# Conditioned linear attention, 16 batches: the low part of the normalised x made by GpSimd in place of VectorE

## What was changed

The low part of x for batches 2 to 15 is made by GpSimd (it made that of batch 1 already), with one semaphore for all of them. In GpSimd's queue the four subtractions of batch i+1 alternate with the four adds of the shift, ahead of the k_lo work; in VectorE's queue they are gone.

```diff
         def xlo_count(n, t):
-            return NT * (n - 2) + t + 1
+            return NT * (n - 1) + t + 1
...
             def turn_x(n, t):
...
-                if n == 1:
-                    sync.wait_ge(x1lo_ready, t + 1)
-                else:
-                    sync.wait_ge(xlo_ready, xlo_count(n, t))
+                sync.wait_ge(xlo_ready, xlo_count(n, t))
...
         # gpsimd
             def x_low(n, t):
                 pool.wait_ge(xhi_ready, NT * n + t + 1)
                 pool.wait_ge(xhat_ready, NT * n + t + 1)
-                nc.gpsimd.tensor_tensor(..., ALU.subtract).then_inc(x1lo_ready, 1)
+                nc.gpsimd.tensor_tensor(..., ALU.subtract).then_inc(xlo_ready, 1)
...
             def first_body():
...
                 weight_low("o", wo_raw, wo_hi, wo_lo, wolo_ready)
+                for t in range(NT):
+                    x_low(2, t)
                 for f in range(NF):
                     k_low(1, f)
...
             def body(i):
                 rstd_of_y(slice(0, NT), NT * i, i - 1)
                 for t in range(NT):
                     shifted(i - 1, t)
+                    if 1 < i < B - 1:
+                        x_low(i + 1, t)
...
         # vector
             def second_body():
                 v_out(1, 0)
-                for t in range(NT):
-                    x_low(2, t)
                 v_out(1, 1)
...
             def body(i):
                 k_out(i, 0)
-                if early:
-                    x_low(i + 1, 0)
                 scaled(i - 1, 0)
                 k_out(i, 1)
-                if early:
-                    x_low(i + 1, 1)
                 k_biases(i, 0)
                 scaled(i - 1, 1)
                 scaled(i - 1, 2)
                 k_out(i, 2)
-                if early:
-                    x_low(i + 1, 2)
                 scaled(i - 1, 3)
                 k_out(i, 3)
                 k_biases(i, 1)
-                if early:
-                    x_low(i + 1, 3)
```

More of the change, by code:

```diff
@@ L195, in attention_kernel @@
             sem(n) for n in ("q_ready", "qmax_ready", "qsum_ready", "qinv_ready"))
-        v_ready, vlo_ready, xlo_ready, x0lo_ready, x1lo_ready = (
-            sem(n) for n in ("v_ready", "vlo_ready", "xlo_ready", "x0lo_ready", "x1lo_ready"))
+        v_ready, vlo_ready, xlo_ready, x0lo_ready = (
+            sem(n) for n in ("v_ready", "vlo_ready", "xlo_ready", "x0lo_ready"))
         att_ready, attlo_ready = sem("att_ready"), sem("attlo_ready")
@@ L429, in x_low @@
                 pool.wait_ge(xhat_ready, NT * n + t + 1)
-                nc.gpsimd.tensor_tensor(x_split[:, t, LO], xhat[:, t, :], x_split[:, t, HI], ALU.subtract).then_inc(x1lo_ready, 1)
+                nc.gpsimd.tensor_tensor(x_split[:, t, LO], xhat[:, t, :], x_split[:, t, HI], ALU.subtract).then_inc(xlo_ready, 1)
             def first_body():
@@ L519, in x_normalise @@
                         act.wait_ge(x_turned, x_turned_count(n - 1))
[L520 to L524, removed]
+                if n >= 2:
                     act.wait_ge(xlo_ready, xlo_count(n - 1, t))
@@ L725, in x0_low @@
                                         xT[:, 0, t, HI].rearrange("p b s -> p (b s)"), ALU.subtract).then_inc(x0lo_ready, 1)
[L727 to L730, removed]
             def power_below(power, value, least=2.0 ** -60):
@@ L1059, in body @@
                 more = i + 1 < B
-                early, further = more and i > 1, i + 2 < B
+                further = i + 2 < B
                 k_out(i, 0)
-                if early:
-                    x_low(i + 1, 0)
                 scaled(i - 1, 0)
                 k_out(i, 1)
-                if early:
-                    x_low(i + 1, 1)
                 k_biases(i, 0)
```

## What the kernel has to compute

```python
xn = _ln(x, ln_w, ln_b)
q = softmax((xn @ Wq + bq).reshape(b, t, h, dh), axis=-1)
k = softmax((xn @ Wk + bk + (1 - mask) * -1e6).reshape(b, t, h, dh), axis=1)
v = ((xn @ Wv + bv) * mask).reshape(b, t, h, dh)
att = einsum('bnhd,bnhl->bhdl', k, v)
y = einsum('bnhd,bhdl->bnhl', q, att).reshape(b, t, d)
scale, shift = split(silu(emb) @ W_emb + b_emb)
hh = silu(_ln(y, ln2_w, ln2_b) * (1 + scale) + shift)
out = x + hh @ W_out + b_out
```

## The kernel as it stood

| | |
|---|---|
| median of 3 runs | 832.83 us (830.2 to 835.94) |
| profiled execution: its time, its span | 831.27 us, 829.5 us |
| TensorE matmul busy | 784.2 us (95%) |
| VectorE busy | 716.8 us (86%) |
| ScalarE busy | 540.2 us (65%) |
| GpSimd busy | 479.8 us (58%) |
| granted TensorE clock, mean | 0.989 |

### One profiled run, no edit

How to read it: one execution, slowest core, us unless ns; L and a number is a source line. 1 busy time by engine, 2 the same in 40 slices (tenths; PEclk the granted TensorE clock), 3 DMA queues, 4 the chain that set the end, 5 groups by cost and what they waited for, 6 DMA issues and landing times.

```text
span 829.5 us, 13718 instructions
## 1 busy us (share of the span) xinstructions
PE 784.2 (95%) x4761; PEld 402.2 (48%) x4761; DVE 716.8 (86%) x1332; ACT 540.2 (65%) x1232; POOL 479.8 (58%) x510
## 2 busy tenths in 40 slices
PE   4989888999999999999999999999999999999976
PEld 4445444454545545454454545445454545554442
DVE  5798999989899898988989898898889888987884
ACT  4478767576857667585757758675775868584651
POOL 1273766566555555755565565656656575556831
PEclk9999999999999999999999999999999999999998
DMA  9745668666777676656777866666877685483725
GB/s 321 267 85 120 168 115 178 124 161 148 114 166 154 168 142 172 128 139 149 142 163 147 171 128 153 144 130 166 152 167 128 154 149 123 112 163 77 128 52 152
DMA packets 292557, 122.71 MB, mean 148 GB/s; under 512 B 267820, under 2 KB 268536, under 8 KB 292488
## 3 DMA queue, kind: packets, MB, share of 16 engines
q1 hardware_dynamic: 292352, 121.74, 66.5%
q10 hardware_dynamic: 136, 0.10, 0.1%
HBM read 38.90 MB, written 16.84 MB: 67 GB/s over the span
## 4 chain that ended last, share of the span: by engine, by line
PE 69%; DVE 18%; ACT 5%; issue 3%; DMA 3%; POOL 2%; SPq 0%; POOLq 0%; DVEq 0%; ACTq 0%
PE bank L1165 67%; DVE yhat L896 2%; DVE v_lo L889 2%; ACT q L600 1%; DVE x_stats L715 1%; DVE y_stats L955 1%; DVE kT L871 1%; PE bank L1238 1%; DVE yhat L950 1%; DVE q_max L908 1%; DVE q L905 1%; DMA qT<-kq_split 1%; DVE h L900 1%; DVE q_bias L910 1%; DMA xin<-in_x 1%
## 5 line engine op out<-in xcount | busy, mean ns | idle before, releaser
L1165 PE MATMUL bank<-wo_hi,hT 128*128 128x512 f16 x512 | 157.4, 383 | 6.9 <-DMA hT<-xh_split 5.8
L1165 PE MATMUL bank<-wv_hi,xT 128*128 128x512 f16 x512 | 156.1, 381 | 2.5 <-DVE yhat L950 2.5
L1165 PE MATMUL bank<-wq_hi,xT 128*128 128x512 f16 x512 | 155.7, 379 | 1.7 <-POOL wq_lo L425 1.6
L600 ACT ACTIVATE q<-q,q_bias 128x64 f32<-128x64 f32 x512 | 128.7, 334 | 23.9 <-DVE q_bias L910 23.5
L1165 PE MATMUL bank<-xT,wk_hi 128*128 128x512 f16 x480 | 142.8, 379 | 0.0
L418 POOL TENSOR_TENSOR kq_split<-q,kq_split 128x512 f16<-128x512 f32 x64 | 74.3, 1161 | 106.6 <-ACT kq_split L602 106.5
L406 POOL TENSOR_TENSOR yhat<-yhat,mod_all 128x512 f32<-128x512 f32 x60 | 88.9, 1492 | 54.4 <-DVE yhat L896 54.4
L410 POOL TENSOR_TENSOR xh_split<-h,xh_split 128x512 f16<-128x512 f32 x64 | 80.0, 1260 | 55.2 <-ACT xh_split L575 55.2
L414 POOL TENSOR_TENSOR kq_split<-kT,kq_split 128x512 f16<-128x512 f32 x64 | 80.3, 1263 | 34.3 <-ACT kq_split L587 34.0
L556 ACT ACTIVATE yhat<-yhat,y_off,y_rstd 128x512 f32<-128x512 f32 x64 | 46.9, 803 | 80.8 <-POOL y_off L395 80.8
L1165 PE MATMUL bank<-wo_lo,hT 128*128 128x512 f16 x256 | 98.2, 384 | 0.0
(11 more groups left out here) (180 smaller groups left out, 1572.6 us busy)
## 6 DMA issues: line engine op xcount, KB each, us to landing
xin<-in_x SPq DMA_DIRECT2D x15, 1024.0 KB, 5.8
out<-xin SPq DMA_DIRECT2D x15, 1024.0 KB, 5.0
mod_all<-mod_rows_scratch SPq DMA_DIRECT2D x16, 512.0 KB, 4.2
mask_raw<-in_mask_BxSx_fk SPq DMA_DIRECT2D x16, 256.0 KB, 5.7
xin<-in_L_cond_W_emb SPq DMA_DIRECT2D x2, 1024.0 KB, 13.9
xin<-in_x SPq DMA_DIRECT2D x4, 256.0 KB, 4.4
h<-in_L_cond_Wk SPq DMA_DIRECT2D x4, 256.0 KB, 6.1
q<-in_L_cond_Wv SPq DMA_DIRECT2D x1, 1024.0 KB, 8.5
```

The lines of the kernel that those rows point to most:

```text
L600: nc.scalar.activation(head, head, ACT.Exp, bias=q_bias[:, t, e:e + 1]).then_inc(qexp_ready, 1)
L1165: last = nc.tensor.matmul(dst, left, right, start=(n == 0), stop=(n == len(pairs) - 1))
```

## Measured

Slower: a run takes 1.5% more time than it did.

| | before | changed |
|---|---|---|
| median | 832.71 us (4 runs) | 844.39 us (844.19 to 845.74, 4 runs) |
| ratio to before | | 1.0152, 95% interval 1.012 to 1.0185 |
| profiled span | 829.5 us | 843.9 us |
| VectorE busy | 716.8 us | 694.3 us |
| GpSimd busy | 479.8 us | 543.9 us |

A forecast was written before the change was run, and what follows sets the result against it. TensorE was taken to set the pace, about 47.8 us a batch. Three quarters of 10.7 us of its waits, 8.0, plus about 1.3 us in the first batches: 832.8 - 9.3 = 823.5 us, range 816 to 833.

The forecast's parts named there:

- TensorE sets the pace, and idles 0.8 us a batch ahead of attention: Mid-run, TensorE bounds a batch of about 47.8 us; its 0.8 us idle awaits VectorE's low part of v, 10.7 us over twelve.
- About 3.1 us a batch leaves VectorE: VectorE's queue loses four subtractions a batch, at a median of 0.77 us each, about 3.1 us a batch.
- The gain would be 9.3 us: Whole kernel: 8.0 us of TensorE's waits plus about 1.3 us in the first batches, taken off 832.8 us.
- three quarters of the waits, 8.0: TensorE's twelve waits ahead of the attention products: three quarters of their 10.7 us would go, 8.0 us.
- 1.3 in the first batches: First batches, where VectorE's queue also holds TensorE back: a gain of about 1.3 us.
- The last x_lo and the last k_lo (the low part of k) come at about their old moments: GpSimd's queue: gaps of 1.46 us and the like absorb the added 4.7 us a batch; transposes of x and k in time.
- the high part of h is no later: ScalarE's high part of h, which waits for the transposed x, would come no later than before.
- Contention gives back 0.3 us for each of four operations: More GpSimd work beside VectorE slows some VectorE operations, giving back 0.3 us for each of four.
- the 1.9 us of the forecast: VectorE's relief left per batch after contention: about 1.9 us, over twice the 0.8 us TensorE wait.
- The rival: GpSimd 2 us late, delaying ScalarE's high parts and VectorE: 0.6 us more per batch, 841 us; slower by over 1%: 0.12.

## Looking back

### Why the prediction was wrong

The forecast was 823.5 us (816 to 833). Measured were 844.4 us, slower by 1.5% (ratio 1.0152, 1.012 to 1.0185). The main cause is where the work stands in GpSimd's queue. Between the four adds of the shift the four subtractions of a batch, which make x_lo (the low part of x), are both late for the transposes of x and beside VectorE's operations with two SBUF inputs. With the same four subtractions ahead of GpSimd's layernorm chain the kernel took 820.3 us; with the low part left out and a spare load of the same form in the changed kernel's place, 830.0 us; with neither, 817.7 us. So of the 26.7 us between 817.7 and 844.4, the load in that place costs 12.4 us, and the deadline of the transposes on top of it 14.4 us. The profiled executions of these two differ by 15.9 us, and 2.4 of them arise in the first batches, where the spare load has four operations fewer. That the two costs would have these sizes one without the other is not shown.

Point by point:

- *TensorE sets the pace, and idles 0.8 us a batch ahead of attention for VectorE's last v_lo (the low part of v), twelve times, 10.7 us in all.* Right for eleven of the twelve, 8.3 us: with the subtractions gone, or early, these waits go, and with them early all of TensorE's waits between 100 and 780 us fall from 16.8 to 5.0 us. The longest, 2.4 us in the first batches, is another case: without any low part of x it stays, at 2.5 us (with the early placement there is no wait at that point).
- *About 3.1 us a batch leaves VectorE.* Too small: in the middle of the run an x_lo took 0.94 us in the mean, 3.8 us a batch, and with no low part made VectorE's busy time fell from 42.5 to 38.2 us a batch.
- *The gain would be 9.3 us: three quarters of the waits, 8.0, and 1.3 in the first batches.* The mechanism was right and the sum too small. Leaving out the operations is worth 15.6 us (833.2 to 817.7), and doing them early on GpSimd 12.9. Over the twelve batches from the second layernorm chain of y on it was 12.4 and 12.7 us, over 1.0 us a batch, more than the wait of 0.8: TensorE's busy time also fell, from 47.1 to 46.8 and 46.7 us a batch, for a reason that stays open. Up to that chain it was a gain of 1.5 us without the low part, and a loss of 1.1 us with the early placement.
- *The last x_lo and the last k_lo (the low part of k) come at about their old moments, and the high part of h is no later.* This is the step that failed. I counted GpSimd's gaps before, such as one of 1.46 us, as room, and did not follow the queue. Counted from the start of GpSimd's layernorm chain of y, the last x_lo ended at 14.9 us in place of 13.2, and the last k_lo at 19.8 in place of 18.6. As the parts of h go into the buffer of x, the four transposes of x then held ScalarE up for 31.2 us in all, where before it was 0.6 us. From there it went through the high part of v and VectorE's in-order queue to the taking of the last v out of PSUM, 0.9 us late, and TensorE's last q product waited for it, 13 times and 9.9 us in all. The 0.8 us wait ahead of attention stayed as well.
- *Contention gives back 0.3 us for each of four operations.* Too small. The mean of VectorE's operation on h rose from 852 to 1346 ns, and that of the two small k_bias operations a batch (they make the bias of the softmax of k) from 619 to 1133 ns. Over ten whole batches VectorE's busy time in a batch fell from 42.5 to 41.0 us, by 1.5, near the 1.9 us of the forecast, but by luck: about 1.0 us of that is v_lo, whose mean was 1034 ns with the spare load and 791 ns here, where the wait for the transposes moved part of it away from GpSimd's work. With the spare load, without that wait, the busy time did not fall at all (42.5 us).
- *The rival: x_lo and k_lo 2 us late, high parts and v_lo held up, 841 us.* This is what happened, with x_lo 1.7 us late, k_lo 1.2 us late, and 0.9 us more a batch in place of 0.6; what it left out is the contention, half of the cost. Everything slower by over 1% had a chance of 12%. The rival rested on a queue that could be followed in the profile; the forecast on a total of gaps.

The Trainium skill, "SBUF — State Buffer", section "Who interferes with whom", says that a VectorE instruction with two SBUF inputs contends with a GpSimd instruction that reads SBUF; its section "Summary: rules for kernel authors" says that the second of the two to issue fully blocks until the first finishes. The traces agree: with the spare load an operation on h that began 0.11 us after the start of a GpSimd add went on for 0.55 us after the end of that add, where alone it takes 0.68 us in all; the operation on v with its input in PSUM kept its 0.73 us, and the taking out of y, beside the early subtractions, its 678 ns.

### What to carry to other kernels

A gap on the receiving engine is room only if it lies before the moment at which the result is needed: follow the queue of that engine through one batch, with the new operations in it, up to each consumer, and look for consumers that wait for a shared buffer and not for the data. When GpSimd gets work, look also at what VectorE does at that moment: beside operations with two SBUF inputs it may cost VectorE as much as it takes off it, beside those that read PSUM, or one SBUF input, VectorE's operations kept their times here. The same 56 operations, 52 of them in another place of GpSimd's queue, made the kernel 12.9 us faster in one case and 11.7 us slower in the other.

### What was not expected of the hardware

VectorE operations of two columns suffer like large ones: one k_bias (128x2), which takes 0.16 us when free, took 1.08 to 1.19 us beside a GpSimd operation. And a load that nothing waits for, 52 GpSimd operations of about 1.2 us when free, cost 29.8 us of kernel time in the kernel before, where VectorE was 86% busy.
